# Third attention: softmax row sums taken from ScalarE's accumulator

**Profiler page.** One profiled execution on the slowest core, in us unless ns is written; L12 is line 12 of the kernel. 1 busy time (PEld: TensorE's weight loads), 2 busy tenths in 40 slices (PEclk: granted clock), 3 DMA queues, 4 the chain that ended last, 5 costly groups with the idle time before them and its releaser, 6 DMA issues. The chain is left out here.

```text
span 7024.4 us, 112627 instructions
## 1 busy us (share of the span) xinstructions
PE 5547.4 (79%) x43709; PEld 2933.0 (42%) x43709; DVE 5310.4 (76%) x8886; ACT 2655.2 (38%) x4403; POOL 2175.1 (31%) x2250
## 2 busy tenths in 40 slices
PE   4659889958739999970899999999920789589998
PEld 3552256622226666650444444444410258523332
DVE  7869987868878888860799888888842577667776
ACT  3534433434326666640333333333310332233332
POOL 0010010010037800006677777777757010000000
PEclk8869999979859999985999999999965889799999
DMA  0000000011121000000111111111111000000001
GB/s 16 1 5 1 25 17 21 9 25 47 55 32 15 20 2 2 2 33 11 13 25 29 23 25 23 25 23 25 23 22 9 3 3 3 2 16 1 1 1 25
DMA packets 129309, 114.96 MB, mean 16 GB/s; under 512 B 72354, under 2 KB 113475, under 8 KB 127107
## 3 DMA queue, kind: packets, MB, share of 16 engines
q1 hardware_dynamic: 65278, 85.60, 4.0%
q0 software_dynamic: 63616, 23.35, 4.0%
q10 hardware_dynamic: 12, 0.39, 0.0%
HBM read 36.72 MB, written 37.86 MB: 11 GB/s over the span
## 5 line engine op out<-in xcount | busy, mean ns | idle before, releaser
L2764 POOL DMA_INDIRECT X<-gat_node_table,edges_idx x1472 | 1401.3, 952 | 475.7 <-issue 447.5
L2782 PE MATMUL edges_bank<-XT,edges_hotT 128*128 128x512 bf16 x4608 | 1401.9, 386 | 0.0
L2782 PE MATMUL edges_bank<-X,edges_hotT 128*128 128x512 bf16 x2304 | 891.6, 387 | 111.1 <-ACT edges_hotT L2808 111.0
L2815 ACT COPY XT<-edges_bank 128x512 f32<-128x512 f32 x576 | 337.8, 586 | 981.1 <-PE edges_bank L2782 981.1
L2782 PEld LDWEIGHTS edges_bank<-XT,edges_hotT 128*128 128x128 bf16 x4608 | 457.5, 99 | 497.4 <-issue 37.4
L1022 DVE TENSOR_TENSOR expd_act_out<-expd_act_out,expd_h 128x1024 f32<-128x1024 f32 x256 | 312.6, 1221 | 201.9 <-ACT expd_act_out L984 201.9
L984 ACT ACTIVATE expd_act_out<-expd_hp 128x1024 f32<-128x1024 f32 x256 | 262.2, 1024 | 525.8 <-PE expd_hp L906 525.8
L2808 ACT COPY edges_hotT<-edges_turn_p 128x512 bf16<-128x512 bf16 x576 | 340.3, 591 | 237.6 <-PE edges_turn_p L2774 237.4
L1438 ACT ACTIVATE GT<-attc_sc,attc_nm 128x256 f32<-128x256 f32 x1024 | 400.5, 481 | 35.4 <-DVE attc_nm L1504 35.3
L2882 DVE TENSOR_TENSOR XT<-XT,edges_own_p 128x3072 f32<-128x3072 f32 x96 | 322.0, 3354 | 89.9 <-ACT XT L2815 51.9
L2872 DVE TENSOR_SCALAR GT<-edges_own_p,edges_place 128x512 bf16<-128x512 f32 x576 | 387.4, 741 | 0.0
(11 more groups left out here) (773 smaller groups left out, 11066.2 us busy)
## 6 DMA issues: line engine op xcount, KB each, us to landing
gat_states<-GT SPq DMA_DIRECT2D x32, 768.0 KB, 3.6
X<-gat_node_table,edges_idx POOLq DMA_INDIRECT x1472
XT<-XT SPq DMA_DIRECT2D x32, 256.0 KB
XT<-XT SPq DMA_DIRECT2D x64, 128.0 KB
XT<-XT SPq DMA_DIRECT2D x128, 64.0 KB
gat_starts<-nodes_zeros SPq DMA_DIRECT2D x4, 1088.0 KB
attb_q<-attb_rows SPq DMA_DIRECT2D x256, 2.0 KB
XT<-XT SPq DMA_DIRECT2D x128, 32.0 KB
```

Source lines behind the costliest of these rows:

```text
L2764: nc.gpsimd.indirect_dma_start(out=rows[:, k, c, :], out_offset=None, in_=q.t_table, in_offset=bass.IndirectOffsetOnAxis(ap=idx[:, k, c:c ...
L2782: m = nc.tensor.matmul(banks[(k * ON_PE + t) % BANKS][:], hotT[:, t % 2, b * P:(b + 1) * P], parts[p][:, b].rearrange("p c u -> p (c u)"), ...
L2815: nc.scalar.copy(fetched[:, (k * GROUPS + t // PER_GROUP) % 2, t % PER_GROUP].rearrange("p c u -> p (c u)"), banks[(k * ON_PE + t) % BANKS ...
```

**Old kernel.**

| what | before |
|---|---|
| time, median of 3 (lowest to highest) | 7031.03 us (7026.46 to 7035.27) |
| the profiled execution: time, span | 7026.19 us, 7024.4 us |
| PE busy, whole span | 5547.4 us (79%) |
| DVE busy, whole span | 5310.4 us (76%) |
| ACT busy, whole span | 2655.2 us (38%) |
| 2300 to 2800 us, inside the stage: PE, DVE, ACT busy | 474.19, 427.33, 333.30 us |
| the same stretch: granted TensorE clock | 1.00 |

**Reference program.**

```python
q = (v @ WQ).reshape(B, S, H, C)
k = (v @ WK).reshape(B, S, H, C)
val = (v @ WV).reshape(B, S, H, C)
scores = jnp.einsum('bshc,bthc->bsth', q, k) * SCALE
A = jax.nn.softmax(scores, axis=2)
u = jnp.einsum('bsth,bthc->bshc', A, val).reshape(B, S, H * C)
return u @ Wout + bout
```

**Change tried.** Each exponential also writes the sum of its 256 results, and the summing on VectorE with its semaphore `totaled` is gone. What waited for `totaled` waits for `summed`, or, where it only kept a buffer of `prob` from being overwritten, waits no more.

```diff
                 def exps(b, hp):
                     act.wait_ge(max_ready, 4 * b + hp + 1)
-                    if 4 * b + hp >= 2:
-                        act.wait_ge(totaled, 4 * b + hp - 1)
                     for n in range(2):
                         for a in range(TPB):
                             m = nc.scalar.activation(prob[:, hp % 2, n, a, :], sc[(0, 1, 1, 0)[hp]][:, n, a * S:(a + 1) * S], ACT.Exp,
-                                                     bias=nm[:, b % 2, n, hp, a:a + 1], scale=scale)
+                                                     bias=nm[:, b % 2, n, hp, a:a + 1], scale=scale,
+                                                     accum_out=rs[:, b % 2, n, hp, a:a + 1])
                     m.then_inc(summed, 1)
 
                 def logs(b):
-                    act.wait_ge(totaled, 4 * b + 4)
+                    act.wait_ge(summed, 4 * b + 4)
...
-                def totals(b, hp):
-                    v.wait_ge(summed, 4 * b + hp + 1)
-                    vec.reduce_sum(rs[:, b % 2, :, hp, :], prob[:, hp % 2], AX.X).then_inc(totaled, 1)
-
...
                         if i + 2 < B:
                             maxima(i + 2, hp)
-                        if hp == 0 and 0 <= i + 1 < B:
-                            totals(i + 1, 3)
-                        if hp and i + 2 < B:
-                            totals(i + 2, hp - 1)
```

More of the change, by code:

```diff
@@ L1267, in attn2 @@
         names = ("loaded", "w_turned", "w_moved", "ab_made", "ab_moved", "less_made", "ab_spread", "ab_ready",
-                 "t_full", "t_moved", "x_full", "x_moved", "s_full", "max_ready", "summed", "totaled", "ln_ready", "r_ready",
+                 "t_full", "t_moved", "x_full", "x_moved", "s_full", "max_ready", "summed", "ln_ready", "r_ready",
                  "r_turned", "r_moved", "st_full", "probT_ready", "pv_done", "o_full", "o_moved", "o_turned", "h_added",
@@ L1271, in attn2 @@
         (loaded, w_turned, w_moved, ab_made, ab_moved, less_made, ab_spread, ab_ready,
-         t_full, t_moved, x_full, x_moved, s_full, max_ready, summed, totaled, ln_ready, r_ready,
+         t_full, t_moved, x_full, x_moved, s_full, max_ready, summed, ln_ready, r_ready,
          r_turned, r_moved, st_full, probT_ready, pv_done, o_full, o_moved, o_turned, h_added,
```

**After the run.** New time over old: 1.0065, so slower.

| what | before | after |
|---|---|---|
| time, median | 7026.14 us (8 runs) | 7071.40 us (8 runs) |
| ratio to before | 1 | 1.0065, 95% interval 1.0054 to 1.0076 |
| span of the profiled execution | 7024.4 us | 7072.7 us |
| first to last start of the scores (L1361) | 2063.8 to 3059.3 us | 2063.4 to 3107.0 us |
| one sequence in the steady stretch at 2500 us | 15.52 us | 16.33 us |

The change made the kernel 45 us slower. In the two profiled executions all of it lies in the stage that it touches: the scores now take 1043.6 us from first to last, where they took 995.5, so 48 us of the 48 us by which the two spans differ. The time of one sequence is read between two copies of `tT` (the queries with their offsets, moved out of PSUM by VectorE once per sequence): they start at 2496.48 and 2512.00 us before, at 2514.64 and 2530.97 us after.

What follows compares the result with a forecast made beforehand. The prediction took TensorE to bound the stage, with ScalarE's exponentials holding it back; 1.66 us before pair 2 plus 0.93 and 0.26 before pair 0 made 2.85 us per sequence, times 64 182 us: 7213 us, range 7105 to 7300.

Steps and rivals of the forecast that it cites:

- TensorE bounds the stage, and VectorE's sums are free: Scores stage: TensorE is busy 474 of 500 us; removing VectorE's sums, 4.8 us per sequence, saves nothing.
- The accumulator comes with a readout on ScalarE, which holds TensorE back: ScalarE's exponentials: each one with a sum costs a small readout more, and these exponentials hold TensorE back.
- The size of the readout: On ScalarE: 0.23 us more per exponential, 0.93 us per group of four, bounds 0.4 and 1.35.
- The two places that pay: Per sequence, 1.66 us before the scores of pair 2; 0.93 plus 0.26 us before those of pair 0.
- The forecast's further 0.26 us for pair 3: Before pair 0's scores: the group ahead eats ScalarE's 0.67 us wait for TensorE and pushes by another 0.26 us.
- The slack of the first path: ScalarE works without pause from 2506.81 to 2512.24, pair 2's scores start at 2512.47: 0.2 us of slack.
- From there to the time: Whole kernel: 2.85 us per sequence, times 64, is 182 us, so 7031 + 182 = 7213 us.
- the forecast's own lower bound: Whole kernel: with 0.4 us per group of four, 1.0 us per sequence, 64 us slower.

**Why the prediction had the right mechanism and a readout two and a half times too dear.**

- **TensorE bounds the stage, and VectorE's sums are free.** Held in the steady part, and nearly so in all. With the row sums left out altogether and no accumulator the kernel took 7019.65 us against 7027.68 (ratio 0.9991, interval 0.9982 to 1.0000). VectorE was busy for 427 of 500 us before, and taking a third of that away was worth 6 to 8 us in 7028.

- **The accumulator comes with a readout on ScalarE, which holds TensorE back.** Held, and it is the main cause of the outcome: with VectorE's sums kept and the accumulator written as well, to a tile that nothing reads, the kernel took 7078.59 us (ratio 1.0069), the whole loss of the change (7071.40 us, ratio 1.0065) and the same 16.33 us per sequence, where the kernel before takes 15.52.

- **The size of the readout.** This is the step that failed. The prediction priced it at 0.23 us per exponential, 0.93 per group of four, from the recorded 247 ns of the smallest ScalarE instruction in the trace (the logarithm of 16 columns) and the overlap of two exponentials that a readout would end. Measured: the readout is 223 ns long by its record, close to the guess, but the overlap does not end. It starts 0.35 us after its exponential, which runs for 0.48, and the next exponential starts 0.10 us later. Exponentials start 0.45 us apart in place of 0.36: 0.09 us each, 0.37 per group. A recorded length was taken for a cost, where instructions overlap and the distance between starts is the cost: 0.22 us long, less an overlap of 0.13. The same overlap taken off the 247 ns would have given about 0.13 us, an estimate from rows of the trace before alone (exponentials 0.48 long and 0.36 apart). The prediction's distance of 391 ns was also busy time divided by the count, which spreads the tail of the last exponential of a group over all four. The Trainium skill (ScalarE: Activation LUTs, section What ACT_TABLE_LOAD costs) states that back-to-back ACTIVATEs overlap by about 93 ns. In this trace two exponentials overlap by 0.12 us, a little more, and an exponential and its readout by as much.

- **The two places that pay.** The prediction had TensorE pay before the scores of pair 2, for the readouts of pairs 0 and 1 less 0.2 us to spare, and before the scores of pair 0, for those of pair 3. The places held. Its own sum with 0.37 in place of 0.93 is 2 x 0.37 - 0.2 + 0.37 = 0.91 us per sequence, 58 us. Tried one by one: the accumulator for pair 3 alone costs 0.36 us per sequence (7048.02 us, ratio 1.0029), for pairs 0 and 1 alone 0.44 (7051.43 us, ratio 1.0040), and for pair 2 alone nothing (7023.71 us, ratio 0.9992), since ScalarE waits 0.67 us for TensorE after that pair's group. The forecast's further 0.26 us for pair 3, the part of pair 2's readouts beyond that wait, fell away: 0.37 is less than 0.67. One wait the prediction did not have: on the path to the scores of pair 2, TensorE loses 0.37 us already at the weighting of pair 0 with the values, which waits for a copy that ScalarE makes behind pair 0's exponentials, and only 0.08 at the scores themselves.

- **The slack of the first path.** Taken a little small. The prediction had ScalarE at work without a pause from 2506.81 to 2512.24 us, with 0.2 us to spare behind it. But the turned exponential in it, at 2509.76, stood behind a logarithm recorded from 2509.51 to 2509.76, and TensorE's scores for it ended at 2509.71: that start was TensorE's doing and did not show as idle time. After the change the same two start 0.11 us apart in place of 0.25, so 0.14 us more of the added work was absorbed. Against that, the last readout of pair 1 ends 1.98 us after its group began (2513.17 to 2515.15) where the group took 1.56, so 0.42 more and not 0.37. Together 2 x 0.37 - 0.2 - 0.14 + 0.05 = 0.45 us, and the path costs 0.44 to 0.45.

- **From there to the time.** 0.81 us in the steady stretch, times 64, is 52 us, and the kernel that keeps the sums is 51 us slower than the one before; 6 to 8 us came back with VectorE's sums gone, which gives 44 to 46 us against the 45 measured. The forecast of 182 us was four times that: the readout was 2.5 times too dear, and at that price the fixed 0.2 us to spare counted for less and 0.26 us were added that fell away. The range began at 7105 us, above even the forecast's own lower bound (64 us, 7095 us), and that bound still rested on 0.4 us for the group and on the smaller slack.

**What to carry to other kernels.**

Moving work from a busy engine that nobody waits for (VectorE, 85% busy, no time lost) to one that is busy for two thirds of the time but stands on the bottleneck's path (ScalarE here) can lose, as it did here; ask who ends the waits of the bound engine, not who is busiest. Price a small added instruction by the distance between the starts of its neighbours, not by its recorded length (0.09 us here, recorded as 0.22). And look at each place in the loop by itself: the same four readouts were free behind one pair's exponentials and cost their full 0.37 us behind another's, so in this kernel the accumulator could be had for nothing in one pair of four, where it also gained nothing.

**What the runs showed of the hardware that was not expected.**

- Writing the accumulator of a ScalarE activation is an instruction of its own, ACTIVATION_READ_ACCUMULATOR, 223 ns by its record for one column, that delays the next activation by only 0.09 us and leaves the activation's length nearly as it was (481 ns before, 489 after, 256 columns).
- The logarithm over 16 columns is recorded as 0.24 to 0.25 us, yet the next activation starts 0.11 us after it when its data are there. So a recorded idle time of zero on ScalarE does not prove that it was ScalarE that set the next start.
- VectorE's sums cost nothing in the steady part (15.52 us per sequence with them, 15.51 without) and a few us while GpSimd worked beside them: from 2166 to 2466 us TensorE waited 18.6 us for ScalarE with them and 14.4 without. In that stretch VectorE's small 128x4 instruction ahead of the exponentials took 326 ns on average in the kernel before, and 172 ns from 2466 to 2766 us, where GpSimd was busy for 8 of 300 us. No run isolates why.
